# A pre-layernorm attention and feed-forward layer on 8 cores: when POOL zeroes the second key diagonal, how many keep-warm products run, and where the output weights' first half is split

### What is the reference?

```
def layer(x, Wq, bq, Wk, bk, Wv, bv, Wo, bo, W, fb):      # x: (4, 1024, 512), weights 512 x 512
    h = layernorm(x)
    q, k, v = (h @ Wn.T + bn, reshaped to (4, 1024, 16 heads, 32))
    # per token, the 16 heads attend to each other
    qk = einsum('bshd,bstd->bsht', rope(q), rope(k)) / sqrt(32)
    out = einsum('bsht,bstd->bshd', softmax(qk), v)
    out = swapaxes(out, 1, 2).reshape(4, 1024, 512)
    x = x + out @ Wo.T + bo
    alpha = mean(abs(W), axis=1, keepdims=True)
    return x + layernorm(x) @ (where(W >= 0, 1, -1) * alpha).T + fb
```

### Which lines change?

POOL waits for the first normalised x before it zeroes the second key diagonal. Between the first transposes and the first products, 4 keep-warm products run instead of 6. The split of the output weights' first half moves up in two queues: its high part on ScalarE ahead of the magnitudes, its low part on VectorE to right behind the transpose of tile 0's probabilities.

```
# ScalarE
             normal1(3)
+            split_hi("o", 0)
             magnitudes()
             exponent(1)
             xT_high(3)
             probs_diagonal(0)
-            split_hi("o", 0)
             split_hi("o", 1)
# GpSimd
             rstd1(0, shift=False)
+            pool.wait_ge(xn_done[0], 1)
             zeros(pool, k_diag[1], k_zeroed[1])
             rstd1(1, shift=False)
# VectorE
             probs_T(0)
+            split_lo(dve, "o", 0)
             xT_low(3)
             denominators(1)
             keys_T(2)
             normalize(1)
             queries_T(2)
             probs_T(1)
-            split_lo(dve, "o", 0)
             keys_T(3)
             split_lo(dve, "o", 1)
# TensorE
             keep_warm(11)
             x_T(0)
-            keep_warm(6)
+            keep_warm(4)
             as_is(k_ps[0], "k", 0)
```

### Where does the old version spend its time?

One profiled execution on the slowest core, in us unless ns is written; L12 is line 12 of the kernel. 1 busy time (PEld: TensorE's weight loads), 2 busy tenths in 40 slices (PEclk: granted clock), 3 DMA queues, 4 the chain that ended last, 5 costly groups with the idle time before them and its releaser, 6 DMA issues.

```text
span 88.0 us, 1484 instructions; the slowest of 8 cores (84.0 to 88.0 us)
## 1 busy us (share of the span) xinstructions
PE 76.6 (87%) x550; PEld 59.2 (67%) x550; DVE 63.4 (72%) x111; ACT 44.6 (51%) x65; POOL 40.8 (46%) x38
## 2 busy tenths in 40 slices
PE   5950799997997984999999997999999999999960
PEld 5940793435885753888787774867687787788850
DVE  4447458846994993994899993998826957876690
ACT  6000096009079369338999989287192644522000
POOL 7909000100429993004686599990050827535500
PEclk9998555999999999999999999999999999999997
DMA  1987899820027956976340005563250000001253
GB/s 15 223 200 251 313 339 345 279 101 0 0 30 294 421 216 144 298 212 180 63 68 0 4 0 140 225 107 111 50 89 0 7 0 0 0 0 46 102 208 122
DMA packets 12582, 11.44 MB, mean 130 GB/s; under 512 B 8736, under 2 KB 8992, under 8 KB 12320
## 3 DMA queue, kind: packets, MB, share of 16 engines
q1 hardware_dynamic: 11712, 9.78, 37.1%
q10 hardware_dynamic: 864, 1.57, 6.5%
HBM read 9.26 MB, written 2.10 MB: 129 GB/s over the span
## 4 chain that ended last, share of the span: by engine, by line
PE 48%; ACT 12%; DVE 12%; POOL 11%; issue 8%; DMA 5%; ACTq 1%; POOLq 0%; DVEq 0%
PE b L641 14%; POOL kT L356 8%; PE b L668 7%; PE b L645 6%; ACT k_diag L254 6%; DMA first<-in_head 5%; PE t_ps L704 4%; PE b L767 4%; PE b L763 4%; PE o_ps L748 4%; PE b L658 3%; DVE xn L455 2%; ACT p_diag L254 2%; POOL qT L356 2%; ACT wo_hi L216 2%
## 5 line engine op out<-in xcount | busy, mean ns | idle before, releaser
L356 POOL TENSOR_TENSOR kT<-k_raw,first 128x512 f32<-128x512 f32 x4 | 8.2, 2061 | 10.4 <-DVE k_raw L496 10.4
L254 ACT ACTIVATE k_diag<-kT 32x512 f32<-32x512 f32 x16 | 10.1, 629 | 4.7 <-POOL kT L356 4.6
L254 ACT ACTIVATE p_diag<-probT 32x512 f32<-32x512 f32 x16 | 10.1, 629 | 2.6 <-DVE probT L541 2.4
L704 PE MATMUL t_ps<-first,xn 128*128 128x128 f32 x32 | 5.3, 293 | 3.7 <-DVE xn L455 3.7
L641 PE MATMUL b<-wv_hi,xT 128*128 128x512 f32 x32 | 8.5, 408 | 0.0
L641 PE MATMUL b<-wo_hi,oT 128*128 128x512 f32 x32 | 8.5, 407 | 0.0
L658 PE MATMUL b<-two_over_e 128*128 128x128 f32 x34 | 7.3, 402 | 1.1 <-DVE two_over_e L557 1.1
L704 PEld LDWEIGHTS t_ps<-first,xn 128*128 128x128 f32 x32 | 4.2, 150 | 5.3 <-DVE xn L455 3.9
L658 PEld LDWEIGHTS b<-two_over_e 128*128 128x128 f32 x34 | 7.0, 313 | 1.1 <-DVE two_over_e L557 1.1
L641 PE MATMUL b<-wq_hi,xT 128*128 128x512 f32 x28 | 7.3, 398 | 0.0
L356 POOL TENSOR_TENSOR qT<-q_raw,first 128x512 f32<-128x512 f32 x4 | 6.3, 1577 | 1.8 <-DVE q_raw L490 1.8
(11 more groups left out here) (81 smaller groups left out, 171.6 us busy)
## 6 DMA issues: line engine op xcount, KB each, us to landing
stage_k<-in_wk SPq DMA_DIRECT2D x4, 256.0 KB, 6.6
stage_q<-in_wq SPq DMA_DIRECT2D x2, 512.0 KB, 9.3
stage_v<-in_wv SPq DMA_DIRECT2D x2, 512.0 KB, 11.5
stage_q<-in_wf SPq DMA_DIRECT2D x1, 1024.0 KB, 5.4
stage_k<-in_wo SPq DMA_DIRECT2D x1, 1024.0 KB, 8.4
x_res<-in_res ACTq DMA_DIRECT2D x4, 256.0 KB, 3.2
v_mem<-v_b SPq DMA_DIRECT2D x4, 256.0 KB, 2.2
v_t<-v_mem SPq DMA_DIRECT2D x4, 256.0 KB, 3.4
```

Source lines behind the costliest of these rows:

```text
L254: last = act.activation(dst[t % 2][quad, r * E:(r + 1) * E], src[quad, :], ACT.Copy)
L356: return pool.tensor_tensor(dst[:].rearrange("p (n h) -> p n h", h=H), src[:].rearrange("p (h n) -> p n h", h=H), small[:, at].unsqueeze(1 ...
L704: last = pe.transpose(cols(t_ps, c), cols(src, c), eye)
```

### How fast was the old version?

| what | value |
|---|---|
| time, median of 3 runs | 89.61 us (89.42 to 93.76) |
| the profiled execution: time | 89.91 us |
| its span, slowest core (core 1) | 88.0 us, mean granted TensorE clock 0.954 |
| core 0 | 84.1 us, clock 1.000 |
| core 3 | 86.6 us, clock 0.980 |
| core 6 | 85.8 us, clock 0.980 |
| core 7 | 84.0 us, clock 1.000 |
| busy in core 1 | PE 76.6, DVE 63.4, ACT 44.6, POOL 40.8 us |
| TensorE busy from 36 to 60 us (core 1) | 23.26 of 24 us |

### Did it help?

Run time went up by 1.8%.

| | kernel before | changed kernel |
|---|---|---|
| median time, first series | 89.70 us (4 executions, 89.42 to 93.76) | 91.18 us (4 executions, 91.12 to 91.28) |
| ratio | | 1.018, 95% interval 1.013 to 1.023 |
| span of each core, profiled execution | 84.0 to 88.0 us | 82.1 to 84.4 us in four cores, 88.2 to 89.1 us in the other four |

The forecast was 86.0 us.

The account below looks back on a forecast made before the run. The path from the first x through statistics, normalisation and transposes to the first products was taken to bound the kernel: 89.6 - 1.45 - 2.6 = 85.6 us, plus 0.4 us for loads, 86.0 us; range 85.0 to 87.8 us.

Parts of the forecast that it names:

- The moved zeroing: At the first x's normalisation on VectorE: with POOL's zeroing of the second key diagonal later, 1.45 us leaves the path.
- The fall to 1.2 GHz: TensorE's clock at the first transposes: the fall after 3.74 us idle cost core 1 about 2.6 us.
- the sum: Whole kernel: 89.6 - 1.45 - 2.6 = 85.6 us, 86.0 with loads; if the clock falls, 87.3 us.
- I expect the clock to stay up: TensorE at the start: waiting about 2.3 us, it keeps 2.4 GHz in most runs, though not surely; 86.0 us.
- Two keep-warm products fewer: Between first transposes and first products: mostly hidden by the x_raw copy at high clock, worth 0.9 us at low.
- The moved split: Output weights' split: fills VectorE's idle 1.62 us, takes 2.61 us out of the stretch behind the keys; 0 to 0.3 us.
- 0.4 us lost to loads that arrive just in time: Weight loads: 0.4 us given back because they now arrive only just in time, making 85.6 us into 86.0 us.
- The strongest way to the other side: At the start: zeroing stretches the x_raw copy by 1.45 us, low clock costs another 1 us; about 90 us; slower 0.04.

### Why was the prediction wrong?

The main cause of the measured outcome is the clock: in every one of the changed kernel's 10 executions at least one pair of neighbouring cores was granted 0.81 of 2.4 GHz, in the profiled one from about 13 us to the end, and those cores took 88.2 to 89.1 us where the others of the same execution took 82.1 to 84.4 us. The slowest core sets the time: 91.2 us. The executions of the kernel before that the ratio of 1.018 was made with took 89.4 to 89.8 us; in later runs on two chips, where the clocks were read, its executions without such a pair took 89.0 us and those with one 93.4 us. With zero weights, where no pair of either kernel dropped, the kernel before took 89.31 us and the changed one 86.83 us. That lies inside the forecast's 85.0 to 87.8 us, but the saving is 2.5 us where the forecast had 3.6 (89.6 - 86.0).

Point by point:

- *The moved zeroing takes 2.00 - 0.55 = 1.45 us off the first normalisation.* Right for the operation: 0.55 us. Counted from a core's first statistics (the first operation on its x) to its end, it took off 1.1 to 1.5 us when POOL's wait was added last, to the other edits; with the wait as the only edit it took 1.3 us on one full-clock core and 0.3 to 0.6 us on three others, which then waited for loads. The traces show the normalisation ending 0.29 us after the zeroing when it started 0.09 us behind it. The Trainium skill, SBUF — State Buffer, "Who interferes with whom", says that a VectorE operation in a two-port mode and GpSimd block each other for the whole instruction. The trace agrees in that the normalisation came to its end only behind the zeroing; in which mode it ran, no trace here shows.
- *The fall to 1.2 GHz costs the slowest core 2.6 us, and less idle time avoids it.* Right for the core that it was read from: its end came 82.7 us after its first statistics, against 80.1 us at full clock. With zero weights, 56 of 80 cores of the kernel before had a mean clock below 0.985 and 2 of 32 of the changed kernel, and holding TensorE back by a 1.48 us copy brought the falls and the 88.9 us back. But the sum took the full 2.6 us from one profiled execution whose slowest core took 88.0 us; in ten executions with zero weights the slowest core of the kernel before took 86.2 to 87.6 us. That is one reason for 2.5 us saved instead of 3.6.
- *"I expect the clock to stay up": here the sum failed.* It knew two states of the clock, kept or fallen to 1.2 GHz for some microseconds at the start, and gave 86.0 or 87.3 us. It left out a third, 0.81 for the rest of the kernel. In the profiled execution of the changed kernel, a core at full clock ended 78.2 us after its first statistics (82.1 - 3.90), and a core at 0.81 ended 84.0 us after them (89.1 - 5.12): 5.8 us more, against the 4.1 us (1.45 + 2.6) that the sum had promised. The sign was in the times before: 93.76 us beside 89.42 and 89.61 us. The forecast passed over it, and it was a second outcome with a price: the later executions of the kernel before split into 89.0 us without such a pair and 93.4 us with one.
- *Two keep-warm products fewer are mostly hidden at the high clock, and worth 0.9 us at the low one.* The first half is wrong: at the high clock the first products began 1.44 us after the start of the transposes instead of 1.83 us, 0.39 us sooner. Some cores gave this back: four of the eight waited 0.18 to 0.67 us for the query weights. At the low clock it was 2.61 us instead of 3.46 (one core of each kernel), 0.85 us: right.
- *The moved split is worth 0 to 0.3 us.* A little small: from tile 2's scores to the second product of probabilities and values behind them, full-clock cores took 9.77 us before (45.91 to 55.68) and 9.41 us after (44.32 to 53.73), 0.36 us; with the split at its old place and only the wait added it stayed at 9.74 to 9.79 us.
- *0.4 us lost to loads that arrive just in time.* Loads did cost, and in part more: with zero weights seven cores waited 0.31 to 1.51 us for the query weights, and the eighth and slowest 1.02 us for the last tile's values. How much of the 0.8 us between 86.0 and 86.83 us is theirs is not shown.
- *The strongest way to the other side: the copy of x_raw is stretched, the clock stays low for longer, 90 us.* The size was near, the way was wrong. The copy took 0.69 us beside the zeroing, and the clock was lost in another way: to 0.81 and not to 1.2 GHz, later, and for good.

The Trainium skill, TensorE: Matmul & The Clock Gate, "Seeing it yourself", describes a peak-current limiter that takes TensorE to 13/16 of its clock when three cores of a die run dense products, for the whole die, and that depends on the data. The level (0.81) and the dependence on the data (0 of 56 pairs with zero weights) agree with what was measured here. Every run here kept all eight cores busy, so the count of cores is not tested. That it takes the whole die does not agree: in the profiled execution cores 0 and 1 had 0.84 and cores 2 and 3 of the same die 0.99 and 0.98, and in another execution one pair of a die fell near 12 us and the other at 35 us.

### What carries over to other kernels?

Look at the granted clock of every core in every execution before comparing two medians: a kernel on all cores may have two outcomes some 4 us apart (89.0 and 93.4 us here), and the ratio then says which outcome each side drew as much as what the change did. Compare executions with the same clocks, or run both kernels once with zero weights, which here kept TensorE out of the 0.81 grant and changed the time of the kernel before by 1% at most (ratio 1.005, 0.999 to 1.012, to its executions without such a pair). The output is then wrong, so this serves for timing only. And a short operation on the path, started just behind a long POOL memset, can cost as much as the memset; a semaphore that puts the memset behind it took 1.45 us off the operation for nothing, of which 0.3 to 1.5 us reached the end of a core, as far as loads arrived in time.

### What did the runs show of the hardware?

- The 0.81 grant comes to pairs of neighbouring cores, one to all four in one execution, and each pair's two cores have nearly equal mean clocks (0.839 and 0.838, 0.836 and 0.835 in one execution; 0.021 apart at most in 59 pairs).
- On the changed kernel a core at 0.81 ended 5.8 us later after its first statistics than one at full clock. TensorE's busy time rose by 8.9 us (74.0 to 82.9 us for the same 546 records), and about 3 us of that went into time in which it had been idle: between 20 and 60 us it idled 2.5 us at full clock and not at all at 0.81.
- When the grant falls matters little before TensorE is the limit: in one execution a pair that fell at 35 us ended 84.1 and 84.7 us after its first statistics, pairs that fell near 12 us 84.0 to 85.7 us.
- An unbroken busy stretch at the start did not decide it: one core's TensorE was busy for 0.40 us of the microsecond before its clock fell, another's was busy from 8 to 14 us without a break and kept the full clock to the end.
- A pair that had fallen to 1.2 GHz and recovered went to 0.81 as well (means of 0.821 and 0.820, 91.2 and 90.8 us, in the changed kernel without POOL's wait).
- With all weights zero it never came, in 14 executions of two kernels.
